# Quotients of a scan attention: reciprocal and multiply on DVE, or a first guess by logarithm and exponential on ACT and a Newton step on DVE

**Profiler page.** How to read it: one execution, slowest core, us unless ns; L and a number is a source line. 1 busy time by engine, 2 the same in 40 slices (tenths; PEclk the granted TensorE clock), 3 DMA queues, 4 the chain that set the end, 5 groups by cost and what they waited for, 6 DMA issues and landing times.

```text
span 512.9 us, 6931 instructions
## 1 busy us (share of the span) xinstructions
PE 420.9 (82%) x2652; PEld 322.2 (63%) x2652; DVE 318.7 (62%) x644; ACT 199.0 (39%) x303; POOL 129.4 (25%) x143
## 2 busy tenths in 40 slices
PE   4999686589998978989999999995658899671546
PEld 1566453355554558759998998895547788541445
DVE  2536787745889945225544454448775765899655
ACT  1542023245766543424444545431506455120111
POOL 1000104964674100212222222203142220132000
PEclk9999997557999988869999999996969999895569
DMA  7700110121211200101111111002011000000002
GB/s 257 217 1 1 34 50 0 42 72 23 74 48 60 64 0 22 33 15 45 54 42 41 53 52 42 1 2 93 0 61 37 1 1 0 1 0 0 2 0 82
DMA packets 12535, 20.80 MB, mean 41 GB/s; under 512 B 2027, under 2 KB 6359, under 8 KB 12503
## 3 DMA queue, kind: packets, MB, share of 16 engines
q1 hardware_dynamic: 12502, 20.37, 12.7%
HBM read 19.25 MB, written 1.05 MB: 40 GB/s over the span
## 4 chain that ended last, share of the span: by engine, by line
PE 64%; DVE 21%; issue 4%; ACT 4%; DMA 3%; POOL 3%; SPq 1%; POOLq 0%; DVEq 0%; ACTq 0%
PE banks L1022 12%; PE banks L1024 12%; PE banks L1023 12%; PE banks L990 3%; PE banks L429 3%; PE banks L450 3%; DVE stats L171 2%; DVE xn_all L182 2%; PE banks L686 2%; DVE arena_f L1692 2%; DVE arena_f L839 2%; PE banks L949 2%; DMA arena_r<-arena_r 2%; PE banks L705 2%; PE banks L970 2%
## 5 line engine op out<-in xcount | busy, mean ns | idle before, releaser
L1022 PE MATMUL banks<-arena_r 128*128 128x256 f32 x248 | 71.0, 286 | 1.3 <-DVE arena_f L1197 1.3
L1023 PE MATMUL banks<-arena_r 128*128 128x256 f32 x248 | 70.8, 285 | 0.0
L1024 PE MATMUL banks<-arena_r 128*128 128x256 f32 x248 | 70.8, 285 | 0.0
L1022 PE MATMUL banks<-xt_hi,arena_r 128*128 128x512 f32 x148 | 62.3, 421 | 9.8 <-DVE xt_lo L231 6.0
L1186 DVE TENSOR_TENSOR arena_r<-arena_f,arena_r 128x1024 fp32r<-128x1024 f32 x25 | 35.0, 1400 | 51.7 <-ACT arena_r L1144 51.7
L1104 POOL TENSOR_TENSOR arena_r<-arena_f,arena_r 128x512 fp32r<-128x512 f32 x25 | 33.3, 1333 | 122.0 <-ACT arena_r L1120 122.0
L1024 PE MATMUL banks<-xt_hi,arena_r 128*128 128x512 f32 x148 | 61.2, 413 | 0.0
L1023 PE MATMUL banks<-xt_lo,arena_r 128*128 128x512 f32 x148 | 61.0, 412 | 0.0
L839 DVE TENSOR_REDUCE arena_f<-banks 128x4 f32<-128x1024 f32 x32 | 38.6, 1215 | 19.8 <-PE banks L949 19.6
L1022 PEld LDWEIGHTS banks<-arena_r 128*128 128x128 f32 x248 | 48.2, 194 | 2.8 <-DVE arena_f L1197 1.4
L1224 DVE TENSOR_TENSOR arena_f<-arena_f 128x1024 f32<-128x1024 f32 x22 | 26.9, 1225 | 35.8 <-ACT arena_f L1136 35.5
(11 more groups left out here) (213 smaller groups left out, 780.0 us busy)
## 6 DMA issues: line engine op xcount, KB each, us to landing
arena_f<-in_l1f_w SPq DMA_DIRECT2D x25, 256.0 KB, 2.6
arena_f<-in_l1a_k SPq DMA_DIRECT2D x8, 512.0 KB, 3.6
arena_f<-in_l2f_w SPq DMA_DIRECT2D x6, 384.0 KB, 2.9
CT<-in_ctx_t SPq DMA_DIRECT2D x2, 512.0 KB, 5.8
X<-in_x SPq DMA_DIRECT2D x2, 512.0 KB, 7.7
CN<-in_ctx SPq DMA_DIRECT2D x1, 1024.0 KB, 11.4
out_x<-X SPq DMA_DIRECT2D x2, 512.0 KB, 3.0
arena_f<-in_l0a_w SPq DMA_DIRECT2D x1, 768.0 KB, 8.2
```

Source lines behind the costliest of these rows:

```text
L1022: pe.matmul(out, ll, rh, start=start, stop=False, skip_group_check=True)
L1023: pe.matmul(out, lh, rl, start=False, stop=False, skip_group_check=True)
L1024: return pe.matmul(out, lh, rh, start=False, stop=stop, skip_group_check=True)
```

**Old kernel.**

| | us |
|---|---|
| median of three runs | 510.78 |
| lowest, highest | 510.61, 510.99 |
| profiled execution, its own time | 514.74 |
| span of the profiled execution | 512.9 |
| busy in the span: PE, DVE, ACT, POOL | 420.9, 318.7, 199.0, 129.4 |
| busy in 446 to 479 us: PE, DVE, ACT, POOL | 13.87, 32.39, 4.45, 8.51 |

**Task.**

```python
def _wkv(w, u, k, v):
    def step(carry, kv_t):
        p, q, o = carry
        kt, vt = kv_t
        no = jnp.maximum(o, u + kt)
        A = jnp.exp(o - no)
        E = jnp.exp(u + kt - no)
        y = (A * p + E * vt) / (A * q + E)
        no2 = jnp.maximum(w + o, kt)
        A2 = jnp.exp(w + o - no2)
        E2 = jnp.exp(kt - no2)
        return ((A2 * p + E2 * vt, A2 * q + E2, no2), y)
...
x = x + jnp.tanh(g_xattn[3]) * _L3_xattn_ref(8, 128, 256, L3_xattn_w, L3_xattn_u, _layernorm(x, axis=-1), ctx_2048)
x = x + jnp.tanh(g_ffn[3]) * _L3_ffn_ref(_layernorm(x, axis=-1), L3_ffn_router_w, L3_ffn_experts_down, L3_ffn_experts_up)
```

**Modification.** The denominators are kept as they are. ACT takes their logarithm and then the exponential of its negative, which gives a first guess g of 1/den. DVE multiplies denominator and numerator by g and forms (den g - 2)(num g), one Newton step with the sign turned; the gate that `add` multiplies by is negated to match. The order on DVE changes too: the quotient of piece n stands behind the sums of piece n + 1, `add(0)` and the moments stand behind the quotient of piece 2, and the last quotient stands ahead of `next_head`. On ACT the first guess of piece 0 stands between the raw exponentials of pieces 1 and 2, the others behind those of piece 3.

```diff
--- before.py
+++ after.py
@@ -1605,6 +1605,10 @@
     ev = [m.work([P, G, P]) for _ in range(PIECES)]
     q_sum = [m.work([P, G, T]) for _ in range(2)]
     p_sum = [m.work([P, G, T]) for _ in range(2)]
+    log_den = [m.work([P, G, P]) for _ in range(2)]
+    guess = [m.work([P, G, P]) for _ in range(2)]
+    minus_gate = m.work([P, 1])
+    den_ready, log_ready, guess_ready = s("den"), s("log"), s("guess")
     wu_in, edges, bounds_ready, tables, faded = s("wu_in"), s("edges"), s("bounds"), s("tables"), s("faded")
     raw, exps, weighted, num_ready = s("raw"), s("exps"), s("weighted"), s("num")
     y_ready, turned = s("y"), s("turned")
@@ -1654,10 +1658,25 @@
         act.wait_ge(bounds_ready, 1)
         for c in range(KC):
             act.activation(here(fade[:, c, :, :]), m.ident.unsqueeze(1).broadcast_to((P, G, P)), ACT.Exp, bias=bounds[:, c, 0:1], scale=0.0).then_inc(faded, 1)
-        for n in range(PIECES):
+        def exponentials(n):
             for kind, into in enumerate((here(z[n]), e[n])):
                 act.wait_ge(raw, 2 * n + kind + 1)
                 act.activation(into, in_blocks(m.bank[2 * (n % 2) + kind][:, :], G), ACT.Exp).then_inc(exps, 1)
+
+        def first_guess(n):
+            act.wait_ge(den_ready, n + 1)
+            after(act, y_ready, n - 1)
+            act.activation(log_den[n % 2], e[n], ACT.Ln).then_inc(log_ready, 1)
+            act.wait_ge(log_ready, n + 1)
+            act.activation(guess[n % 2], log_den[n % 2], ACT.Exp, scale=-1.0).then_inc(guess_ready, 1)
+
+        exponentials(0)
+        exponentials(1)
+        first_guess(0)
+        exponentials(2)
+        exponentials(3)
+        for n in range(1, PIECES):
+            first_guess(n)
 
     def head(dve):
         norm.scale(dve, 0, lambda j: m.xn_all[:, j, :])
@@ -1684,30 +1703,35 @@
             else:
                 m.step(dve.tensor_tensor(ev[n], e[n], values(n), ALU.mult))
             m.wait_steps(dve)
-            m.step(dve.tensor_tensor(e[n], e[n], past(Q), ALU.add))
+            dve.tensor_tensor(e[n], e[n], past(Q), ALU.add).then_inc(den_ready, 1)
             dve.tensor_tensor(ev[n], ev[n], past(S), ALU.add).then_inc(num_ready, 1)
 
         def quotient(n):
-            m.wait_steps(dve)
-            m.step(dve.reciprocal(e[n], e[n]))
-            m.wait_steps(dve)
+            dve.wait_ge(guess_ready, n + 1)
             dve.wait_ge(num_ready, n + 1)
-            dve.tensor_tensor(y[n], ev[n], e[n], ALU.mult).then_inc(y_ready, 1)
+            m.step(dve.tensor_tensor(e[n], e[n], guess[n % 2], ALU.mult))
+            m.step(dve.tensor_tensor(ev[n], ev[n], guess[n % 2], ALU.mult))
+            m.wait_steps(dve)
+            dve.scalar_tensor_tensor(y[n], e[n], 2.0, ev[n], ALU.subtract, ALU.mult).then_inc(y_ready, 1)
 
         def add(g):
             for q in range(G // 2 * g, G // 2 * (g + 1)):
                 dve.wait_ge(turned, q + 1)
-                dve.scalar_tensor_tensor(m.X[:, 2 * q:2 * q + 2, :], in_blocks(m.bank[4 + q][:, :], 2), m.tg[:, 3:4],
+                dve.scalar_tensor_tensor(m.X[:, 2 * q:2 * q + 2, :], in_blocks(m.bank[4 + q][:, :], 2), minus_gate[:, 0:1],
                                          m.X[:, 2 * q:2 * q + 2, :], ALU.mult, ALU.add).then_inc(m.x_done, 2)
 
-        for n in range(PIECES):
-            sums(n)
-            if n == KC:
-                add(0)
-                next_moments(dve, 0)
-            elif n == PIECES - 1:
-                next_head(dve)
-            quotient(n)
+        m.step(dve.tensor_scalar(minus_gate[:, :], m.tg[:, 3:4], -1.0, None, ALU.mult))
+        sums(0)
+        sums(1)
+        quotient(0)
+        sums(2)
+        quotient(1)
+        sums(3)
+        quotient(2)
+        add(0)
+        next_moments(dve, 0)
+        quotient(3)
+        next_head(dve)
         add(NG - 1)
 
     def tensor(pe):
```

More of the change, by code:

```diff
@@ L1686, in sums @@
             m.wait_steps(dve)
-            m.step(dve.tensor_tensor(e[n], e[n], past(Q), ALU.add))
+            dve.tensor_tensor(e[n], e[n], past(Q), ALU.add).then_inc(den_ready, 1)
             dve.tensor_tensor(ev[n], ev[n], past(S), ALU.add).then_inc(num_ready, 1)
         def quotient(n):
+            dve.wait_ge(guess_ready, n + 1)
+            dve.wait_ge(num_ready, n + 1)
+            m.step(dve.tensor_tensor(e[n], e[n], guess[n % 2], ALU.mult))
+            m.step(dve.tensor_tensor(ev[n], ev[n], guess[n % 2], ALU.mult))
             m.wait_steps(dve)
-            m.step(dve.reciprocal(e[n], e[n]))
-            m.wait_steps(dve)
-            dve.wait_ge(num_ready, n + 1)
-            dve.tensor_tensor(y[n], ev[n], e[n], ALU.mult).then_inc(y_ready, 1)
+            dve.scalar_tensor_tensor(y[n], e[n], 2.0, ev[n], ALU.subtract, ALU.mult).then_inc(y_ready, 1)
         def add(g):
```

**Outcome.** The kernel now needs 1.4% more time.

The changed kernel took 519.72 us (median of four executions, 517.92 to 521.51) against 510.81 us (510.61 to 510.99) of the kernel before: a ratio of 1.0143, 95% interval 1.0094 to 1.0192. It is slower; 507.0 us had been forecast. Medians here are of all executions, while a ratio and its interval compare only those within 1.5% of the fastest of their kernel, so the two need not agree.

The account below looks back on a forecast made before the run. DVE alone was taken to set the order up to the last stage's scaling: 4.2 us saved, less about 0.3 us for POOL and 0.1 us for the gate, left 3.8 us, nearly all reaching the end: 507.0 us, 506.0 to 509.0.

Parts of the forecast that it names:

- a saving of 3 x 3.99 - 4 x 1.94 = 4.2 us: DVE's path to the last stage's scaling: three old quotients of 3.99 us give way to four new of 1.94 us.
- the negated gate: Negating the gate that the addition multiplies by was to give back about 0.1 us of the saving.
- The price of the new quotient: On DVE: three operations of the multiply's kind, the last behind the 0.69 us of the second, estimated at 1.94 us.
- The pace of 0.61 us: On DVE: the pace assumed for the new quotient's three operations, which are of the multiply's kind.
- The wait of the sums of piece 1 on POOL: Sums of piece 1 follow piece 0's at once and wait for POOL's two products, giving back about 0.3 us.
- one table load as likeliest: On ACT: one 1.28 us load before the first logarithm, fitting under piece 1's sums.
- the case that ends near 507.5 us: Two loads per piece on ACT: the guess takes 3.8 us against about 5.6 us of DVE work per piece.
- The slower case that the prediction named: Two table changes per piece, each stalling ACT twice its 1.28 us: guesses of 6.3 us, about 515 us; slower overall 0.07.

**Why the prediction was wrong.**

**The main cause.** In the kernel before, POOL's two products for each of pieces 1 and 2 ran under a 3.35 us reciprocal on DVE, and those for piece 3 under the addition to x and the moments; these operations of DVE have one full-size input from SBUF, and neither engine slowed the other. The change removed the reciprocal and reordered DVE's work, and the products now run beside scans and multiplies, which have two inputs from SBUF: there the two engines take turns, one instruction at a time. The stretch of DVE work up to the scaling of the last stage's rows grew from 30.99 to 33.22 us, instead of falling to about 27. With the products moved from POOL to DVE in the changed kernel, the stretch fell to 30.73 us, in spite of 3.7 us more work on DVE. The new order, which puts the sums of piece 1 beside the products that they wait for, was not tried apart from the new quotient, so the share of each in the loss is read from the timeline alone.

**The terms of the sum.** The forecast of 507.0 us took DVE alone to set the order. Its sum was a saving of 3 x 3.99 - 4 x 1.94 = 4.2 us (three old quotients on the path to the scaling, four new ones), with 0.3 us given back for a wait on POOL and 0.1 us for the negated gate.
- The price of the new quotient, 1.94 us, was right where POOL is idle (1.93 us) and wrong for the first two, which took 3.86 us each while POOL worked: 2 x 1.92 = 3.8 us lost. This is the step that failed, and with it the premise that POOL can hold DVE up only by a wait and not lengthen its operations. The pace of 0.61 us was read from multiplies at which POOL was idle, and the change itself made POOL busy there.
- The wait of the sums of piece 1 on POOL was put at 0.3 us from POOL's old durations. These sums took 5.87 us instead of 3.70: the first product took 2.04 us instead of 1.2, and the second scan 2.28 instead of 1.2. That is 2.2 us, 1.9 more than forecast.
- The last quotient slowed POOL's two small operations of the layer norm (the first took 0.75 us instead of 0.23), and the scaling waited 0.2 us for them.
- Together some 6 us, which turns the forecast of 3.8 us saved into 2.3 us lost, gate included. Behind the stretch another 0.45 us were lost, where TensorE turns the last two pieces: it took 1.74 us, mostly at 1.2 GHz (granted clock 0.50 from 490 to 491 us), instead of 1.17 us, mostly at 2.4 GHz (0.92 from 486 to 487 us). Why the clock rose later against this work was not tried.

The saving itself was nearly right: with the products on DVE in both kernels, so that POOL is out of the way, the changed one is 34.69 - 30.79 = 3.9 us shorter in this stretch. But the products then cost DVE 3.7 us, so against the kernel before the stretch gains only 0.2 us.

**ACT.** The prediction took one table load as likeliest and two per piece, at the load's 1.28 us, as the case that ends near 507.5 us. There were two per piece, eight in all, one ahead of each logarithm and one ahead of each exponential of a guess, and they were hidden: the first guess was ready 1.95 us before its quotient could start, the others longer before theirs. With the logarithms replaced by copies and no load at all, the stretch was the same, 33.23 us; with the loads and activations alone added to the kernel before, it stayed at 31.01 us. The slower case that the prediction named, changes of tables that cost twice their row, did not come: the loads took 1283 ns on average, and an activation that waited for nothing else began 0.01 to 0.02 us behind its load. The Trainium skill, "ScalarE: Activation LUTs", section "What ACT_TABLE_LOAD costs", adds a drain of 1.38 us to each; this trace shows none.

**The total.** The first comparison showed 8.9 us more, of which the stretch and the rows behind it explain 2.7 us. The traced executions show another 2.25 us in stages that both kernels share: the granted clock fell from 2.4 to 1.2 GHz at about 75.5 us in the changed kernel and 83 us in the other, though TensorE had been equally busy up to then. The remaining 3.9 us are that the traced execution of the kernel before took 514.74 us: the four timed ones, 510.61 to 510.99 us, lie at the low end of what 23 executions of it took on another chip, 510.54 to 519.08 us. A second set of 12 executions of the changed program began the stretch at 443.31 us in its traced one, not 448.86, with the clock at 2.4 GHz from 75 to 80 us; the kernel before with unused work on ACT began it at 449.05 us, with a granted clock of 0.51 of 2.4 GHz there, and its time did not differ from that of the kernel before (ratio 1.0003, 0.9966 to 1.0039). So one program can have its clock fall early or late, and an early fall came with DVE's old work as well; whether the change makes it more frequent, single traces cannot show. In that second set the changed kernel was 0.79% slower (0.37 to 1.20%), where 2.7 us are 0.5%. Whether the remaining 0.3% is anything but spread is not settled, and neither is why the four timed executions of the kernel before were all so short.

**What to carry to other kernels.**

Before an operation is replaced, see what the other engines do under it: a slow one-input operation on DVE can be the time in which POOL reads SBUF at no cost, as under the 3.35 us reciprocal here, and a faster replacement with two inputs from SBUF can make that time cost something: two quotients of 3.86 us instead of 1.93. A pace read from rows at which POOL is idle holds only where POOL will be idle; where operations with two inputs from SBUF will meet POOL's, count the two engines' durations one after the other (4.4 us here, of which 3.86 were measured). When the program's stages before the change shift by several us between executions, judge a change of 2 us by the stretch that it acts on, and by many executions.

**What the hardware showed that was not expected.**

- DVE's operations with two inputs from SBUF and POOL's take turns by whole instructions: a scan that started 0.17 us ahead of POOL's product kept its 1.23 us and made the product last 2.04 us instead of 1.2; the next scan started 0.07 us behind POOL's next product and lasted 2.28 us, while that product kept its 1.27 us. Two products and the three operations of a quotient, 4.4 us if taken one after the other, took 3.86 us side by side.
- POOL's operation on 128 x 4 elements, 0.23 us alone, took 0.75 us behind a DVE multiply of 128 x 512.
- Executions of the kernel before lay between 510.54 and 519.08 us on one chip, and one program's stretch began at 443.31 us in one execution and 448.86 us in another.
